# Causal masks of an attention stage: from mask matmuls on TensorE to VectorE and GpSimd

**Profiler page.** How to read it: one execution, slowest core, us unless ns; L and a number is a source line. 1 busy time by engine, 2 the same in 40 slices (tenths; PEclk the granted TensorE clock), 3 DMA queues, 4 the chain that set the end, 5 groups by cost and what they waited for, 6 DMA issues and landing times. The chain is left out here.

```text
span 1367.6 us, 21613 instructions
## 1 busy us (share of the span) xinstructions
PE 1256.6 (92%) x6712; PEld 885.1 (65%) x6713; DVE 571.1 (42%) x1026; ACT 555.7 (41%) x1002; POOL 366.2 (27%) x379
## 2 busy tenths in 40 slices
PE   4799999999999998997997886899998999999995
PEld 3575445445454453885786665788877888778884
DVE  3336666676776763443551134422232222322221
ACT  4363665665765665332321134322242222322221
POOL 7221131221221301011044642223322232223321
PEclk9655999999999999996999898999999999999998
DMA  4920111211211100422266365633235333433332
GB/s 146 50 62 20 44 46 26 55 32 32 54 40 33 47 17 2 177 108 78 46 88 94 43 131 139 216 62 61 54 54 138 61 57 55 134 61 61 55 56 36
DMA packets 66469, 94.81 MB, mean 69 GB/s; under 512 B 25366, under 2 KB 25622, under 8 KB 66276
## 3 DMA queue, kind: packets, MB, share of 16 engines
q1 hardware_dynamic: 47652, 56.59, 16.3%
q0 software_dynamic: 16448, 33.18, 14.9%
q10 hardware_dynamic: 2304, 4.20, 1.3%
HBM read 49.62 MB, written 27.37 MB: 56 GB/s over the span
## 5 line engine op out<-in xcount | busy, mean ns | idle before, releaser
L777 ACT ACTIVATE b_e<-b_sc_t 128x512 f32<-128x512 f32 (+3 forms) x384 | 179.7, 485 | 147.7 <-PE b_sc_t L708 99.7
L812 DVE TENSOR_REDUCE b_mx<-b_ring 128x1 f32<-128x512 f32 (+3 forms) x384 | 195.7, 546 | 94.8 <-PE b_ring L681 46.9
L45 PE MATMUL e_ps_y<-W,e_hh 128*128 (+1 forms) x560 | 185.3, 413 | 19.2 <-DVE e_hl L1611 15.1
L45 PE MATMUL e_ps_g<-W,e_xh 128*128 (+1 forms) x560 | 186.6, 415 | 14.2 <-DVE W L876 10.7
L45 PE MATMUL e_ps_u<-W,e_xh 128*128 (+1 forms) x560 | 172.4, 389 | 0.0
L705 PE MATMUL b_sc_t<-W 97*128 97x512 f32 (+3 forms) x384 | 153.9, 424 | 2.2 <-issue 2.2
L705 PEld LDWEIGHTS b_sc_t<-W 97*128 97x128 f32 x384 | 73.0, 194 | 125.3 <-ACT b_e L777 98.0
L1420 POOL DMA_INDIRECT v<-xn,e_pairs x54 | 62.9, 1166 | 317.6 <-issue 227.2
L681 PE MATMUL b_ring<-W 96*128 96x512 f32 (+3 forms) x384 | 141.9, 415 | 1.2 <-issue 0.9
L1606 DVE TENSOR_TENSOR v<-e_ps_u,v 128x512 f32<-128x512 f32 x70 | 48.3, 690 | 226.3 <-PE e_ps_u L45 226.1
L1611 DVE TENSOR_TENSOR e_hl<-e_ps_h,e_hh 128x512 fp32r<-128x512 f32 x70 | 48.4, 691 | 221.5 <-ACT e_hh L1574 221.5
(11 more groups left out here) (204 smaller groups left out, 1888.5 us busy)
## 6 DMA issues: line engine op xcount, KB each, us to landing
stage<-in_w SPq DMA_DIRECT2D x14, 1024.0 KB, 10.5
W<-W SPq DMA_DIRECT2D x128, 64.0 KB, 2.0
W<-b_lo SPq DMA_DIRECT2D x128, 64.0 KB, 2.0
stage<-in_wg SPq DMA_DIRECT2D x7, 1024.0 KB, 10.1
out<-c_h SPq DMA_DIRECT2D x16, 256.0 KB, 2.1
xn<-c_xn SPq DMA_DIRECT2D x16, 256.0 KB, 2.0
v<-xn ACTq DMA_DIRECT2D x16, 256.0 KB, 5.3
out<-v POOLq DMA_DIRECT2D x16, 256.0 KB, 7.0
```

The source lines that it names most:

```text
L45: last = pe.matmul(out, l, r, start=(i == 0), stop=(i == len(terms) - 1))
L777: act.activation(e[:, j % (2 * HPG), 0:w], sc_t[j % ST][:, 0:w], ACT.Exp, scale=SCALE).then_inc(ex, 1)
L812: dve.tensor_reduce(out, ring_bank((kind, n, what))[:, 0:width(what)], AXX, ALU.max).then_inc(mx_ok, 1)
```

**Starting point.**

- median of 3 runs: 1379.92 us (1377.68 to 1387.07)
- the profiled execution: 1369.3 us, span 1367.6 us
- busy: TensorE, its weight loads, VectorE, ScalarE, GpSimd: 1256.6, 885.1, 571.1, 555.7, 366.2 us
- mask matmuls of `score`, line 684: 256, 231 ns each
- mask matmuls of `score_t`, line 708: 256, 231 ns each
- first mask of `score_t`, last: 143.9 us, 538.1 us

**Reference program.**

```python
h = (emb[x] @ W + b) * sqrt(512)
q, k, v = split((layernorm(h) @ W_qkv.T + b_qkv).reshape(B, S, 16, 96))   # B, S = 2, 1024
q, k = rope(q), rope(k)
attn = einsum('bihk,bjhk->bijh', q, k) / sqrt(32)
attn = where(triu(ones(S, S), 1), -10000, attn)                            # causal
out = einsum('bijh,bjhk->bihk', softmax(attn, axis=2), v)
h = h + out.reshape(B, S, 512) @ W_out.T + b_out
h = h + experts(layernorm(h))        # a shared expert and the top 3 of 7
```

**Patch.** The two mask matmuls are gone. VectorE adds the mask (now 128 x 512, bfloat16) while it takes the maximum of a diagonal piece, with one tensor_tensor_reduce that also writes the masked scores back to PSUM. Diagonal blocks of `score_t` go unmasked through the exponential, and GpSimd then sets the entries over the diagonal to zero with one affine_select for four heads. `weigh` and `sum` run two blocks behind in place of one; `e` has three buffers in place of two, and the third lies where the output projection's weights were, which are now loaded at the start of the last unit. The slots of `weigh`, `sum` and the reciprocals within a block move too.

```diff
--- before.py
+++ after.py
@@ -32,6 +32,7 @@
+LOWEST = -3.0e38
@@ -137,10 +138,7 @@
                 for g in range(GT):
                     sp.wait_ge(gathered[g], QT * 16)
                 const["clear"](sp)
-                sp.dma_start(keep["out_w"], t["out_w"].rearrange("(c p) n -> p c n", p=P)
-                             ).then_inc(keep["out_w_in"], 16)
                 const["end"](sp)
-                sp.wait_ge(keep["out_w_in"], 16)
 
             @block.gpsimd
             def _(pool):
@@ -397,7 +395,7 @@
 
 def phase_b(nc, t, keep):
 
-    vo, ident, identb, cs = keep["q"], keep["ident"], keep["identb"], keep["cs"]
+    vo, ident, cs = keep["q"], keep["ident"], keep["cs"]
     rs, wq, wr, q3t, k3t = keep["rs"], keep["wq"], keep["wr"], keep["q3t"], keep["k3t"]
     with ExitStack() as ctx:
         sb = lambda n, s, d: ctx.enter_context(nc.sbuf_tensor("b_" + n, s, d))
@@ -412,7 +410,9 @@
         mx = sb("mx", [P, NQ, HPG, SPB], F32)
         mx2 = sb("mx2", [P, 2, HPG, SPB], F32)
         mxt = keep["mxt"]
-        e = sb("e", [P, 2 * HPG, QB], F32)
+
+        pair = sb("e", [P, 2, HPG, QB], F32)
+        e = [pair[:, 0, :, :], pair[:, 1, :, :], keep["e_room"]]
         pvs = sb("pvs", [P, QB], F32)
         sums = sb("sums", [P, QB], F32)
         rc, rn, hi = keep["rc"], keep["rn"], keep["hi"]
@@ -469,6 +470,13 @@
         def ends(i):
             return i == NB - 1 or blocks[i + 1][1] == 0
 
+        def diagonal(i):
+            Q, kt = blocks[i]
+            return kt * P >= Q * QB
+
+        def masked_of(n, i):
+            return n * sum(map(diagonal, range(NB))) + sum(map(diagonal, range(i + 1)))
+
         def offset(i):
 
             Q, kt = blocks[i]
@@ -485,7 +493,8 @@
 
             out = spread(n, scores_of(0, 0), 0.02, 0.30) + [(0.36, ("maxima", n, 0))]
             if n + 1 == UNITS:
-                return sorted(out + [(0.1 + 0.2 * c, ("out_w", n, c)) for c in range(DC)], key=lambda step: step[0])
+                return sorted(out + [(0.0, ("out_load", n, 0))]
+                              + [(0.3 + 0.15 * c, ("out_w", n, c)) for c in range(DC)], key=lambda step: step[0])
             for p, (start, split) in enumerate(((0.0, 0.1), (0.12, 0.22), (0.35, 0.45), (0.55, 0.65))):
                 out += [(start, ("proj", n + 1, p)), (split, ("split", n + 1, p))]
                 out += [(split + 0.02 * (h + 1), ("top", n + 1, (p, h))) for h in range(HPG)]
@@ -513,7 +522,7 @@
             work = sum(QB - offset(i) for i in range(NB))
             out, at, parts = [], 0.0, []
             for i in range(NB):
-                behind = (n, i - 1) if i > 0 else (n - 1, NB - 1)
+                behind = (n, i - 2) if i > 1 else (n - 1, NB + i - 2)
                 for h in range(HPG):
                     out.append(("score_t", n, i * HPG + h))
                     at += (QB - offset(i)) / HPG / work
@@ -521,18 +530,20 @@
                         out.append(ready.pop(0)[1])
                     if behind[0] < 0:
                         continue
-                    if h == 1:
+                    if h == 0:
                         out.append(("weigh", *behind))
-                    elif h == HPG - 1:
+                    elif h == 2:
                         out.append(("sum", *behind))
                         if ends(behind[1]):
                             assert not parts
                             parts = [("norm", behind[0], (blocks[behind[1]][0], r)) for r in range(RECS)]
-                    if parts and (h % 2 == 0 or behind[0] == n):
+                    if parts:
                         out.append(parts.pop(0))
             assert not ready and not parts
             if n + 1 == UNITS:
-                out += [("weigh", n, NB - 1), ("sum", n, NB - 1)] + [("norm", n, (0, r)) for r in range(RECS)]
+                for i in range(NB - 2, NB):
+                    out += [("weigh", n, i), ("sum", n, i)]
+                out += [("norm", n, (0, r)) for r in range(RECS)]
             return out
 
         every = [(b, g) for g in range(GROUPS) for b in range(BATCH)]
@@ -596,6 +607,11 @@
                         sp.wait_ge(mxt_ok, place[kind, n, Q])
                         sp.dma_start(q3t[KS:KS + 1, b, Q, :, :].rearrange("o h (k q) -> o (h k) q", q=P).bitcast(F32),
                                      mxt[:, Q, :].bitcast(F32)).then_inc(row_in[Q], 16)
+                    elif kind == "out_load":
+                        sp.wait_ge(lo_ok, UNITS * PROJ)
+                        sp.wait_ge(top_ok, UNITS * PROJ * HPG)
+                        sp.dma_start(keep["out_w"], t["out_w"].rearrange("(c p) n -> p c n", p=P)
+                                     ).then_inc(keep["out_w_in"], 16)
                 sp.wait_ge(set_, 1)
                 for b in range(BATCH):
                     sp.dma_start(k3t[KS:KS + 1, b, :, :].rearrange("o h s -> o (h s)").bitcast(F32), ones[:, :]
@@ -622,6 +638,13 @@
                             pool.wait_ge(*sent)
                         pool.tensor_tensor(lo[:, u, :], rc[:, u, :], hi[:, u, :].bitcast(F32), ALU.subtract
                                            ).then_inc(lo_ok, 1)
+                    elif kind == "score_t" and what % HPG == HPG - 1 and diagonal(what // HPG):
+
+                        i = what // HPG
+                        pool.wait_ge(ex, n * NH + (i + 1) * HPG + ST)
+                        own = e[i % 3][:, :, 0:P]
+                        pool.affine_select(out=own, in_=own, compare_op=ALU.is_ge, fill=0.0, base=0,
+                                           pattern=[[0, HPG], [1, P]], channel_multiplier=-1).then_inc(masked, 1)
                     elif kind == "norm" and what[1] == RECS - 1:
                         Q = what[0]
                         pool.wait_ge(rec_ok, (n * NQ + turn(Q) + 2) * RECS)
@@ -677,12 +700,8 @@
                     free(("score", n, piece))
                     out = ring_bank(("score", n, piece))
                     w, at = width(piece), qt * P - Q * QB
-                    diag = s + w == (qt + 1) * P
-                    mm = pe.matmul(out[:, 0:w], q3t[0:KS, b, Q, h, at:at + P], k3t[0:KS, b, h, s:s + w],
-                                   start=True, stop=not diag)
-                    if diag:
-                        mm = pe.matmul(out[:, w - P:w], identb[:, :], keep["mask_q"][:, :], start=False, stop=True)
-                    mm.then_inc(smax, 1)
+                    pe.matmul(out[:, 0:w], q3t[0:KS, b, Q, h, at:at + P], k3t[0:KS, b, h, s:s + w],
+                              start=True, stop=True).then_inc(smax, 1)
 
                 def maxima(n, Q):
                     if Q == 0:
@@ -701,12 +720,8 @@
                     if h == 0 and kt == 0:
                         pe.wait_ge(row_in[Q], n * 16 + 16)
                     pe.wait_ge(ex, n * NH + j + 1)
-                    diag = kt * P >= Q * QB
-                    mm = pe.matmul(sc_t[j % ST][:, 0:QB - off], k3t[0:KS + 1, b, h, kt * P:(kt + 1) * P],
-                                   q3t[0:KS + 1, b, Q, h, off:QB], start=True, stop=not diag)
-                    if diag:
-                        mm = pe.matmul(sc_t[j % ST][:, 0:P], identb[:, :], keep["mask_k"][:, :], start=False, stop=True)
-                    mm.then_inc(st, 1)
+                    pe.matmul(sc_t[j % ST][:, 0:QB - off], k3t[0:KS + 1, b, h, kt * P:(kt + 1) * P],
+                              q3t[0:KS + 1, b, Q, h, off:QB], start=True, stop=True).then_inc(st, 1)
 
                 def weigh(n, b, g, i, which):
 
@@ -714,14 +729,17 @@
                     if which == 0:
                         if n == 0 and i == 0:
                             pe.wait_ge(v_ok, TILES)
-                        pe.wait_ge(ex, n * NH + (i + 1) * HPG + ST)
+                        if diagonal(i):
+                            pe.wait_ge(masked, masked_of(n, i))
+                        else:
+                            pe.wait_ge(ex, n * NH + (i + 1) * HPG + ST)
                     if kt == 0:
                         pe.wait_ge((pv_out, sum_out)[which], n * NQ + turn(Q) + 1)
                     ends = kt == (Q + 1) * SPB - 1
                     for h in range(HPG):
                         lhs = vo[:, b * TPB + kt, g * P + h * DK:g * P + (h + 1) * DK] if which == 0 else ones[:, :]
                         mm = pe.matmul(acc[which][h * DK:(h + 1) * DK, off:QB], lhs,
-                                       e[:, (HPG * i + h) % (2 * HPG), 0:QB - off], start=(kt == 0), stop=ends)
+                                       e[i % 3][:, h, 0:QB - off], start=(kt == 0), stop=ends)
                     if which == 1:
                         mm.then_inc(pv, 1)
 
@@ -773,8 +791,8 @@
                         w = QB - offset(j // HPG)
                         act.wait_ge(st, n * NH + j + 1)
                         if j % HPG == 0:
-                            act.wait_ge(pv, n * NB + NB + j // HPG - 1)
```

(39 more changed lines are left out.)

**Forecast.** The prediction took TensorE to set the pace of attention: 67 us of mask matmuls removed, less about 27 us of new waits on VectorE and ScalarE, gives 40 us, so 1380 becomes 1340 us, range 1318 to 1364.

**After the run.** The edit saved 3.0% of the run time.

| | before | after |
|---|---|---|
| median | 1379.76 us (1377.68 to 1387.07) | 1340.55 us (1338.58 to 1342.77) |
| ratio | | 0.9704, interval 0.967 to 0.9738 |
| profiled span | 1367.6 us | 1336.9 us |
| last product of attention begins | 543.7 us | 504.5 us |
| attention unit (mean of four) | 53.75 us | 48.94 us |

The gain is 39.2 us, and attention ends 39.2 us earlier. The spans of the two profiled executions differ by less (30.7 us), because what follows attention, where nothing was changed, took 8.5 us longer in the second (831.2 us from the end of the last product, against 822.7); in the six kernels of the experiments it took 822 to 825 us. TensorE was busy 750 us of it in both; why it waited longer in the second is open.

What follows compares the result with a forecast made beforehand.

Steps and rivals of the forecast that it cites:

- TensorE sets the pace: In attention, 144 to 540 us, eight units: TensorE is busy 299.4 of 300 us at full clock, more than any other engine.
- A mask costs 0.13 us, 8 us a unit: Mask matmuls on TensorE: 0.04 us of its own plus about 0.09 of unhidden weights each; 67 us in all.
- Some 27 us of new waits on VectorE and ScalarE: In attention, the loss set against the 67 us gain: TensorE now waits on maxima, with ScalarE at about 77%.
- lumpy: VectorE's load in a unit, 36 to 37 us of about 42, comes unevenly, and four score banks lend little slack.
- The forecast's shares: Busy shares in an attention unit: VectorE 36 to 37 us of about 42, ScalarE about 77%.
- Sums two blocks behind hide the selects: GpSimd's eight selects a unit, some 10 us in 42, are hidden apart from some 2 us at the end.
- the bound that the forecast used: Each 128x512 select on GpSimd takes up to the 1.28 us of its other 512-wide work.
- The later reciprocals help: Later norm steps in attention move the reciprocals behind VectorE's busiest maxima, which helps; no size given.
- Leaving the first wait for out_w may give 1 us: Dropping the first wait for the output projection's weights may give 1 us.
- The sum: Whole kernel: 67 us less about 27 us of new waits gives 40 us; 1380 becomes 1340 us.

**Why the prediction was right, and two of its terms were not.**

**The main cause.** The kernel became faster because TensorE, which set the pace of attention, lost 512 mask matmuls. The reordering alone, with the masks left on TensorE, took 1376.5 us beside 1374.16 us for the kernel before (ratio 1.0023); moving only the score masks as well gave 0.9873, moving only those of the transposed scores 0.9843, and both gave 0.9704 in the timed comparison of the whole change, 1340.55 us against 1379.76. A steady unit fell from 53.75 to 48.94 us.

**"TensorE sets the pace", right.** It was busy in 214.5 of 215.0 us over four units, and a unit became 4.8 us shorter, most of the 5.9 us that its mask matmuls had cost.

**"A mask costs 0.13 us, 8 us a unit", too high.** With the order kept and no work added elsewhere, taking the 64 masks out made a unit shorter by 54.72 - 48.85 = 5.87 us: 0.09 us a mask, 47 us in eight units where the prediction had 67. In the order of before, with the masked maxima on VectorE and no select, it was 53.75 - 48.06 = 5.69 us. The forecast priced every mask by one place, that in front of a 512-wide score. There its price holds. TensorE's timeline (start, duration), before:

```profile
305.15 0.23 PE L708 MATMUL b_sc_t<-mask_k,identb 128*128 128x128 bf16 x1
305.19 0.71 PE L681 MATMUL b_ring<-W 96*128 96x512 f32 x2
305.75 0.39 PE L705 MATMUL b_sc_t<-W 97*128 97x512 f32 x1
```

and after:

```profile
239.79 0.62 PE L703 MATMUL b_ring<-W 96*128 96x512 f32 x2
240.25 0.40 PE L723 MATMUL b_sc_t<-W 97*128 97x512 f32 x1
```

From the mask's start past two scores it was 0.60 us, and the same two scores take 0.46: 0.14 us. In front of the products with the values or with ones, where 68 of the 256 masks of four units stand, a mask is worth less. Before:

```profile
293.81 0.39 PE L681 MATMUL b_ring<-W 96*128 96x512 f32 x1
294.04 0.23 PE L684 MATMUL b_ring<-mask_q,identb 128*128 128x128 bf16 x1
294.20 1.06 PE L723 MATMUL b_acc<-b_e,b_ones 128*32 128x512 f32 x8
```

and after:

```profile
244.42 0.40 PE L703 MATMUL b_ring<-W 96*128 96x512 f32 x1
244.75 1.07 PE L741 MATMUL b_acc_v<-b_e,v 128*32 128x512 f32 x8
```

From the score to the products it was 0.39 us and is 0.33: 0.06 us, since the score alone takes 0.33 there and not 0.23. It is less between narrow matmuls too. Two 128-wide transposed scores, before:

```profile
389.22 0.33 PE L705 MATMUL b_sc_t<-W 97*128 97x128 f32 x1
389.39 0.23 PE L708 MATMUL b_sc_t<-mask_k,identb 128*128 128x128 bf16 x1
389.43 0.31 PE L705 MATMUL b_sc_t<-W 97*128 97x128 f32 x1
389.57 0.23 PE L708 MATMUL b_sc_t<-mask_k,identb 128*128 128x128 bf16 x1
389.74 0.64 PE L723 MATMUL b_acc_v<-b_e,v 128*32 128x256 f32 x8
```

and after:

```profile
362.84 0.44 PE L723 MATMUL b_sc_t<-W 97*128 97x128 f32 x2
363.20 0.85 PE L741 MATMUL b_acc<-b_e,b_ones 128*32 128x384 f32 x8
```

From the first score to the products behind the pair it was 0.52 us and is 0.36: 0.08 us a mask. What is left, 0.18 us a score, is far more than a quarter of the 0.23 us of a 512-wide one, and about as long as one load of these weights, 0.19 us. How the 0.09 us on average splits over all places was not worked out. The distance from a mask's start to the next start is no price either: it sums to 4.9 us a unit, 1 us less than taking the masks out gave. The Trainium skill, TensorE: Matmul & The Clock Gate, section "Step-by-step: what each phase is for", says that the weights of the next tile load while this tile's matmul runs; the trace agrees, and it fits that a mask's passage of 0.04 us leaves too little time for a load of 0.19.

**"Some 27 us of new waits on VectorE and ScalarE", wrong in its reason and three times too large.** With plain maxima and no select at all the ratio was 0.9714 against 0.9704, and a unit took 48.85 us against 48.94: the added work costs 0.1 us a unit, under 1 us in all. VectorE is busy 154 of 196 us over four units and TensorE waits for it nowhere in them. Its load was indeed lumpy (busy 4.96 of the 5 us from 226 on), but the four banks held. One block behind it was otherwise: with the masks moved, no select and the old order, VectorE was busy 152 of 192 us and TensorE waited for it 3.3 us in four units; whether the masked maxima bring that or the faster TensorE alone was not tried. What new waits the changed kernel has, 4.6 us in four units by the profile, are for ScalarE, and they are the same when nothing is added. They need the new order and the score masks off TensorE together: one block behind there are none in four units, and in the new order with the score masks left on TensorE they are 1.1 or 1.2 us. The forecast's shares, some 87% for VectorE and 77% for ScalarE, came out as 79% and 71%, since a unit is 48.94 us long and not 42. ScalarE's timeline at one of these waits has two copies of the next unit's projections, 1.28 us, before the exponential that TensorE waits for:

```profile
224.98 0.60 ACT L795 ACTIVATE b_e<-b_sc_t 128x512 f32<-128x512 f32 x1 [0.58 <-PE b_sc_t L723]
225.61 1.28 ACT L778 ACTIVATE W<-stage 32x512 fp32r<-32x512 f32 x2
226.79 0.57 ACT L795 ACTIVATE b_e<-b_sc_t 128x512 f32<-128x512 f32 x1
```

and TensorE meanwhile:

```profile
226.32 0.40 PE L703 MATMUL b_ring<-W 96*128 96x512 f32 x1
227.42 0.50 PE L723 MATMUL b_sc_t<-W 97*128 97x512 f32 x1 [0.70 <-ACT b_e L795]
```

The order costs 0.8 to 1.0 us a unit by the traces: 54.72 against 53.75 with all masks on TensorE, and 48.85 against 48.06 with them gone, where the two-block kernel had nothing added (1332.5 us, ratio 0.9714) and the one-block kernel kept the masked maxima (1325.46 us, 0.9661). That is some 7 us in all; with all masks on TensorE the medians show only 2.3 us of it. The waits account for part: 4.6 us in four units for ScalarE against 3.3 for VectorE one block behind. Where the rest goes is open.

**"Sums two blocks behind hide the selects", right.** A select takes 0.635 us, half of the bound that the forecast used. One block behind, TensorE waits for it in the narrow blocks, behind GpSimd's 1.26 us product. With the masks moved and that order kept, the kernel took 1357.45 us (1343.68 to 1369.59), and with the select left out of it 1325.46. So in that order the select costs some 30 us, waits and lower clock together, and the new order, which costs about 7 us, saves them. Distance and slots were changed together, so which of the two hides the select is not shown apart.

**"The later reciprocals help", not shown.** Without the select, the kernel that keeps them in their old places is the faster one (1325.46 us against 1332.5 in the new order with nothing added). TensorE waits for VectorE's combined maxima there, 3.8 us in all over the span of attention, and in the changed kernel for maxima only once, 0.4 us; so the later place may help with these waits. It was not tried by itself.

**"Leaving the first wait for out_w may give 1 us", not seen.** The attention stage's first matmul began at 63.8 us before and at 63.7 us after.

**The sum.** Forecast per unit: 8.3 gained, 3.4 lost, 4.9 kept. Measured: 5.9 gained by the masks, 1.0 lost by the order, 0.1 by the added work, 4.8 kept. That the forecast of 1340 us was met so closely, at 1340.55, is luck: two errors of about 20 us cancelled, as the masks brought 20 us less and the losses were 19 us smaller than was said. That TensorE's time for the masks would come out of the kernel's time was right; how much, and what would be lost again and why, was not.

**What to carry to other kernels.**

Price a matmul by what stands behind it, at each width that occurs: a short one costs its own passage plus the weight load that it leaves exposed, here 0.09 us on average where its passage is 0.04, and between 0.06 and 0.14 by place. High busy time of a helper engine is not a wait: at 79% busy and with four banks of slack VectorE cost TensorE nothing in one order of the steps and 0.8 us a unit in the other, and leaving the added work out is the run that tells. If work moves to a third engine between producer and consumer, look at what else stands in that engine's queue, and give the consumer one more block of distance before judging the move.

**What the runs showed of the hardware that was not expected.**

- In the kernel with the masks moved but the sums one block behind, a wait of 1.27 us, in a stretch where TensorE was busy 3.23 of 4.50 us, was followed by 17.1 us at half clock (0.50, that is 1.2 GHz). The same wait, 1.27 or 1.28 us long at the same step, stood in each of the four units before it, and those show a clock of 1.00 throughout. The Trainium skill, TensorE: Matmul & The Clock Gate, section "What's actually happening", says that the gate follows how busy TensorE has recently been; the trace agrees as to the direction. Why this wait and not its neighbours is open.
- A maximum with a mask added, written back to PSUM, costs VectorE hardly more than a plain one: 710 ns against 684 for 512 columns, and four units of the changed kernel hold only 154.29 - 149.06 = 5.2 us more VectorE time than with plain maxima, for 128 of them, 0.04 us each.
- One affine_select over four heads' 128 x 128 squares took 0.635 us on GpSimd, where its operations with two inputs of 128 x 512 elements took 1.28 us.
